# Moving the interleaved pieces of a side computation to other places among the vector engine's moves

## The chip, the cores and the metric

The kernel runs on one core of a Trainium2 chip. The metric is the time of one execution in device microseconds (us). Engines are named as in the profile: PE is TensorE (PEld its weight loads), DVE is VectorE, ACT is ScalarE, POOL is GpSimd.

## What is computed

For 16 batches of 256 tokens with 256 features, four blocks follow one another, each added to `x` with a gate `tanh(g)`. The reference, cut:

```python
x = x + tanh(g_xattn[0]) * L0_xattn(layernorm(x), ctx, ctx, ...)   # 16 heads, contextual positions (CoPE)
x = x + tanh(g_ffn[0])   * L0_ffn(layernorm(x), ...)               # 8 experts, top 2, and a shared one
x = x + tanh(g_xattn[1]) * L1_xattn(layernorm(x), ctx, ...)        # plain attention, 16 heads
x = x + tanh(g_ffn[1])   * L1_ffn(layernorm(x), ...)               # gated self-attention, 16 heads
# CoPE: gates = sigmoid(logits); pos = reversed cumsum of gates, at most 63
#       logits += table[floor(pos)] and table[ceil(pos)], weighted by the fraction of pos
# an expert: swiglu(h) = min(h0, 7) * sigmoid(1.702 * min(h0, 7)) * (clip(h1, -7, 7) + 1), h = (x w1 + b1) * (x w3 + b3)
```

## The kernel before

Work is cut along two lines that share the engines. The **core** is the CoPE attention: one head of one batch in a slot `s`, 256 of them. The **side** is all the rest of a batch (the end of the CoPE block, the experts, plain attention, gated attention), written for each engine as a generator that yields after each of its 110 pieces. A third generator, **ahead**, prepares the core's projections for the next batch. A batch's side starts 20 slots after its core and takes 16 slots and a bit. With q = (s - 20) mod 16, the entry `PLAN[q]` says which pieces slot q takes. Below, "slot q" is meant in this sense. Slots with core and side work together are there for 15 batches (the last of these lacks q = 12 and up), the 16th batch's side runs alone at the end.

There is no dynamic scheduler: every engine runs its instructions in the order in which they were issued, and semaphores make it wait.

- **`core_vector`** (DVE), slot s: six masks (L722), `rises` (L697), then six predicated moves (L731), number n = 0 to 5, each of which needs the one before it; then the scan of positions for the next head (L689), the scan of steps (L749), and two reductions (L755). The second string of a `PLAN` entry names the places at which side pieces stand on DVE: "1" is after move 1, "4" after move 4, "5" after the scan L689, "6" after the reductions.
- **`core_scalar`** (ACT), slot s: a copy of `shift` (L570), the gates of the next head (L539, L542), its scores (L549), the exponentials of an earlier head (L581); then the F pieces of the side; the copy of the transposed probabilities (L597); the M pieces; `slope` (L605, after DVE's last move), `shift` (L558, after the scan L689); ahead pieces; the L pieces.
- **`core_tensor`** (PE), slot s: F pieces, the transposes of the probabilities (L275), the raw scores of head s + 2 (L351), M pieces, the table product of head s + 1 (L453, which needs `slope`), ahead pieces, L pieces.
- **`core_pool`** (POOL), slot s: after DVE's masks and `rises` four operations on whole 128 x 512 tiles in SBUF, back to back: L632, L636, L642, L646. Then its own side pieces, as many as the slot has places.

The letters F, M, L in the first string of a `PLAN` entry count the pieces at these positions on PE and ACT. Both strings are written so that PE is one piece ahead of DVE in slots 1 to 6.

The pieces that the change touches:

- Experts: for expert e, piece 4 + 2e is `gate_part(e)` on DVE (two products u from PSUM and `h`, L962, then the minimum L973) and piece 5 + 2e is `linear_part(e)` with `accumulate(e - 1)`: two products L962, the clip L978, `eg = (eth + 1) * eg` (L980), `a = (el + 1) * eg` (L983), two accumulations L989. On ACT, piece 5 + 2e is `tanh` of the minimum (L903), then the two halves of `h` (L882) that L962 of the same piece on DVE reads. On PE it is the two products `up` (L810) and `down(e - 1)` (L823).
- Piece 27 (plain attention) and piece 71 (gated attention) stack the query parts: four stacks on PE (L330), each copied by ACT (`copy_stacks`, L337). PE goes on to stack 2 only when ACT has copied stack 0, and so on. The scores of the 16 heads, pieces 28 to 43 and 72 to 87 (L351), need all four. On DVE a reduction (L1273) takes the row maxima of two heads at a time.

What L980 and L983 read and write:

```python
nc.vector.tensor_scalar(k.el, k.u[:, 1], -LIMIT, LIMIT, ALU.max, ALU.min)             # L978
nc.vector.scalar_tensor_tensor(k.eg, k.eth, 1.0, k.eg, ALU.add, ALU.mult)             # L980
nc.vector.scalar_tensor_tensor(k.a[:, e % 2], k.el, 1.0, k.eg, ALU.add, ALU.mult)     # L983
```

`el`, `eth`, `eg`, `u` and `a` lie in SBUF. L962 and L989 have one input in PSUM and one in SBUF, the moves work on PSUM with masks in SBUF.

Of the kernel before, what the change touches and what calls it, by code (L numbers as in the profile page):

```python
# [39 lines left out]
F = 256  # L40
# [63 lines left out]
LAG = 4  # L104
AHEAD_PLACE = 3
LATE = (10, 11)
MAXIMA = (4 * "F" + 12 * "M" + 4 * "L", "0" + 8 * "4" + 12 * "5")
VALUES = (6 * "F" + 5 * "L", 11 * "5")
PLAN = [("FMM", "346"), ("FFML", "245"), ("FFL", "145"), ("FFL", "455"), ("FFL", "145"), ("FFML", "4455"),
        ("FFL", "4456"), ("FFMLL", "1346"), MAXIMA, VALUES, ("FFFML", "00066"),  # L110
        ("FFMM", "0346"), ("FMML", "046"), MAXIMA, VALUES, ("FFFML", "00066"), ("FF", "13")]
AHEAD = [1, 1, 1, 1, 1, 1, 0, 0, 2, 1, 1, 1, 2, 1, 1, 1]
G = B * H
SLOTS = G + H + LAG + 1
# [2 lines left out]
def side_plan(s):  # L117

    b, q = divmod(s - H - LAG, H)
    rest = PLAN[H] if q == 0 and 1 <= b <= B else ("", "")  # L120
    new = PLAN[q] if 0 <= b < B else ("", "")
    return rest[0] + new[0], rest[1] + new[1]
# [1693 lines left out]
```

How the kernel before makes its waits and increments, by code:

```python
    def step(ins, wait=True):  # L170
        count[0] += 1
        ins.then_inc(sem, 1)
        if wait:
            eng.wait_ge(sem, count[0])
        return count[0]
# [16 lines left out]
        @block.sync  # L192
        def _(sp):
            n = 0
            for g, group in enumerate(groups):
                for src, destinations, _ in group:
                    rows = len(destinations)
                    sp.dma_start(k.stage[:, n:n + rows, :], src.rearrange("(r p) n -> p r n", p=P))\
                        .then_inc(sem[GROUP_LOADS[g]], 16)
                    n += rows
            for dst, src in small_loads:
                sp.dma_start(dst, src).then_inc(sem["loads"], 16)
            if small_loads:
                sp.wait_ge(sem["loads"], 16 * len(small_loads))
# [1 line left out]
        @block.tensor  # L206
        def _(pe):
            for n in range(len(blocks)):
                if n in after:
                    pe.wait_ge(sem[GROUP_LOADS[after[n]]], 16 * len(groups[after[n]]))
                if n >= 8:
                    pe.wait_ge(sem["evacuated"], n - 7)
                for c in range(NC):
                    last = nc.tensor.transpose(k.bank[n % 8][:, c * P:(c + 1) * P],
                                               k.stage[:, n, c * P:(c + 1) * P], k.ident[:])
                last.then_inc(sem["transposed"], 1)
# [13 lines left out]
        @block.vector  # L230
# [4 lines left out]
                if view == "parity":  # L235
                    firsts += 1
                    dve.wait_ge(sem["first"], firsts)
                    for par in range(2):
```

## Time and profile before

| what | value |
|---|---|
| time, median of 3 runs | 4830.64 us (4817.24 to 4835.23) |
| the profiled execution's own time | 4817.24 us |
| its span, first to last instruction | 4815.5 us |
| busy: PE, DVE, ACT, POOL | 69%, 81%, 50%, 29% |
| mean granted TensorE clock | 0.756 |
| first and last start of the core's masks (L722) | 170.5 and 4542.6 us |

The page of the profile gives the busy time of each engine. The timeline gives each group of equal instructions with its start and length, and in brackets the idle time of its engine before it, with what ended that idle time. A start can lie a little ahead of the end of the instruction before it, as the engine's pipeline overlaps them.

### The profile page before, as it was taken

The page shows a single profiled execution, that of the slowest core. Times are in us where ns is not written, and L with a number is a line of the kernel's source. Part 1 is how long each engine was busy: PE and PEld are TensorE (multiplying, and loading weights), DVE is VectorE, ACT ScalarE, POOL GpSimd, SP SyncE. Part 2 cuts the span into 40 slices and gives each one's busy share as a digit, 9 for nine tenths or more (in the row PEclk, how much of TensorE's full clock was granted, in tenths as well). Part 3 has the DMA queues.
Part 4 walks back from the last instruction along what each step waited for, and adds up shares of the span by engine and source line. Part 5 has one row for each costly group of instructions (what it writes and reads, how often), then busy time and mean ns, then how long its engine had stood idle before and what let it go on. Part 6 is the DMA issues. An engine that isn't in the chain of part 4 may idle for free.

```text
span 4815.5 us, 64497 instructions
## 1 busy us (share of the span) xinstructions
PE 3298.9 (69%) x21126; PEld 2192.7 (46%) x21126; DVE 3905.9 (81%) x8619; ACT 2416.4 (50%) x5505; POOL 1372.6 (29%) x1125
## 2 busy tenths in 40 slices
PE   3347677676767767676776767767676776767686
PEld 2126354453544536354453535445354453635363
DVE  3699788897888879788887978889798888988853
ACT  2454555545555555554545455555555545455432
POOL 0242322323232232232323232232323223232300
PEclk7558677686877769687786967769687776968787
DMA  4000000000000000000000000000000000000000
GB/s 132 13 1 5 1 12 1 12 1 1 12 1 12 1 10 3 1 12 1 12 1 3 10 1 12 1 12 1 1 12 1 12 1 12 1 1 7 1 8 3
DMA packets 42690, 40.92 MB, mean 8 GB/s; under 512 B 6468, under 2 KB 42342, under 8 KB 42360
## 3 DMA queue, kind: packets, MB, share of 16 engines
q1 hardware_dynamic: 42360, 36.85, 2.5%
q8 instruction: 167, 2.74, 0.2%
q14 instruction: 163, 1.34, 0.1%
HBM read 32.64 MB, written 4.19 MB: 8 GB/s over the span
## 4 chain that ended last, share of the span: by engine, by line
DVE 43%; PE 26%; issue 13%; ACT 13%; POOL 2%; DVEq 0%; POOLq 0%; ACTq 0%; DMA 0%; SPq 0%
DVE banks L731 9%; DVE u L962 4%; PE banks L810 4%; DVE masks L722 4%; DVE row_negmax L1273 4%; PE banks L366 4%; DVE c L689 3%; PE banks L288 3%; PE banks L297 3%; DVE steps L749 3%; PE banks L275 3%; PE banks L330 2%; DVE o L989 2%; DVE eg_eth L980 2%; ACT core_prob L581 2%
## 5 line engine op out<-in xcount | busy, mean ns | idle before, releaser
L731 DVE COPY_PREDICATED banks<-masks,banks 128x448 f32<-128x448 int16 (+5 forms) x1536 | 1030.6, 671 | 37.2
L632 POOL TENSOR_TENSOR steps<-slope,rises 128x512 f32<-128x512 f32 x256 | 301.5, 1178 | 2290.6 <-DVE masks L722 2175.5
L810 PE MATMUL banks<-xn,w 128*128 128x256 f16 x6912 | 872.8, 288 | 94.2 <-DVE u L962 47.1
L810 PEld LDWEIGHTS banks<-xn,w 128*128 128x128 f16 x6912 | 699.5, 103 | 261.5 <-DVE u L962 55.6
L689 DVE TENSOR_TENSOR_SCAN c<-gate,cap 128x514 f32<-128x514 f32 x256 | 371.5, 1451 | 63.2 <-POOL neg_rest L642 62.0
L1273 DVE TENSOR_REDUCE row_negmax<-banks 128x4 f32<-128x1024 f32 x256 | 297.3, 1216 | 141.6 <-PE banks L351 141.6
L722 DVE TENSOR_SCALAR masks<-shift 128x512 int16<-128x512 int16 x1536 | 334.6, 288 | 91.0 <-ACT shift L558 86.8
L642 POOL TENSOR_TENSOR neg_rest<-shift,c 128x512 f32<-128x512 bf16 x256 | 295.6, 1155 | 248.4 <-ACT shift L570 177.0
L823 PE MATMUL banks<-w,a 128*128 128x256 f32 x1152 | 287.5, 394 | 77.2 <-DVE o L989 75.4
L646 POOL TENSOR_TENSOR partial<-partial,core_scores 128x512 f32<-128x512 f32 x256 | 336.6, 1315 | 0.1
L882 ACT ACTIVATE h<-banks,b 128x256 f32<-128x256 f32 x576 | 239.6, 467 | 187.8 <-PE banks L810 187.1
L636 POOL TENSOR_TENSOR partial<-slope,neg_rest 128x512 f32<-128x512 f32 x256 | 324.9, 1269 | 0.0
L275 PE MATMUL banks<-ident,core_prob 128*128 128x128 f32 x1024 | 203.6, 333 | 163.3 <-ACT core_prob L581 151.9
L903 ACT ACTIVATE eg_eth<-eg_eth 128x512 f32<-128x512 f32 x144 | 90.7, 630 | 447.6 <-DVE eg_eth L973 447.5
L749 DVE TENSOR_TENSOR_SCAN steps<-keep,steps 128x512 f32<-128x512 bf16 x256 | 308.8, 1206 | 1.0
L962 DVE SCALAR_TENSOR_TENSOR u<-banks,b,h 128x256 f32<-128x256 f32 x576 | 249.5, 475 | 46.1 <-PE banks L810 27.1
L1123 PE MATMUL banks<-eg_eth,h 64*128 64x256 f16 x1024 | 261.9, 375 | 21.0 <-ACT small L1193 18.3
L453 PE MATMUL banks<-table,core_queries 64*128 64x256 f16 x512 | 119.0, 320 | 229.2 <-ACT slope L605 227.4
L823 PEld LDWEIGHTS banks<-w,a 128*128 128x128 f32 x1152 | 213.8, 196 | 121.4 <-DVE a L983 92.7
L351 PE MATMUL banks<-h,eg_eth 64*128 64x256 f16 x1024 | 157.1, 407 | 156.0 <-DVE row_negmax L1273 131.1
L1124 PE MATMUL banks<-small,pick 64*128 64x256 bf16 x1024 | 261.4, 377 | 0.0
L597 ACT ACTIVATE core_pT<-banks 128x512 f32<-128x512 f32 x256 | 153.4, 599 | 204.8 <-PE banks L275 204.6
(262 smaller groups left out, 7317.5 us busy)
## 6 DMA issues: line engine op xcount, KB each, us to landing
stage<-in_L_ffn_w SPq DMA_DIRECT2D x16, 512.0 KB, 5.5
ahead<-in_ctx SPq DMA_DIRECT2D x32, 128.0 KB, 2.2
ahead<-in_x SPq DMA_DIRECT2D x32, 128.0 KB, 2.4
u<-in_ctx SPq DMA_DIRECT2D x32, 128.0 KB
x<-in_x SPq DMA_DIRECT2D x32, 128.0 KB
out<-x SPq DMA_DIRECT2D x32, 128.0 KB, 1.8
stage<-in_L_ffn_w SPq DMA_DIRECT2D x8, 256.0 KB, 6.2
stage<-in_L_ffn_sw SPq DMA_DIRECT2D x2, 512.0 KB, 4.4
```

The costliest lines, as they stand in the source:

```text
L275: last = nc.tensor.transpose(bank[:, c * S + t * P:c * S + (t + 1) * P], src[:, t, c * P:(c + 1) * P], k.ident[:])
L632: nc.gpsimd.tensor_tensor(k.steps[:, g % 2], k.slope[:], k.rises[:, g % 2], ALU.mult)\
L636: nc.gpsimd.tensor_tensor(k.partial[:], k.slope[:], k.neg_rest[:], ALU.mult).then_inc(sem["core_steps"], 1)
L646: nc.gpsimd.tensor_tensor(k.partial[:], k.partial[:], k.core_scores[:, g % 3], ALU.add)\
L689: nc.vector.tensor_tensor_scan(k.c[:].rearrange(flat)[:, ::-1], k.gate[:].rearrange(flat)[:, ::-1], k.cap[:].rearrange(flat)[:, ::-1], 0.0 ...
L722: last = nc.vector.tensor_scalar(k.masks[:, n], k.shift[:, :, 0:S], b, None, ALU.bitwise_and)
L731: move = nc.vector.copy_predicated(tab[:, :, 0:S - b], k.masks[:, n, :, 0:S - b], tab[:, :, b:S])
L749: summed = step(nc.vector.tensor_tensor_scan(z.rearrange(flat)[:, ::-1], k.keep[:].rearrange(flat)[:, ::-1], z.rearrange(flat)[:, ::-1], 0 ...
L810: last = nc.tensor.matmul(k.bank[bank][:, f * S:(f + 1) * S], w[:, e, a, c, par, f * P:(f + 1) * P], k.x_parts[:, b, c, :], start=(n == 0) ...
L823: last = nc.tensor.matmul(k.bank[7][:, t * D:(t + 1) * D], k.a[:, e % 2, f, t * P:(t + 1) * P], k.w2[:, e, f, :], start=(f == 0), stop=(f ...
L962: nc.vector.scalar_tensor_tensor(k.u[:, par, f, :], k.bank[5 + m % 2][:, f * S:(f + 1) * S], k.b3[:, par, f, e:e + 1], k.h1[:, m % 2, f, : ...
L1273: nc.vector.tensor_reduce(k.row_negmax[:, :, h - 1:h + 1].rearrange("p t h -> p h t"), both, axis=AX.X, op=ALU.max, negate=True).then_inc( ...
```

## The change

It alters two constants, no instruction:

```diff
-MAXIMA = (4 * "F" + 12 * "M" + 4 * "L", "0" + 8 * "4" + 12 * "5")
+MAXIMA = (5 * "F" + 12 * "M" + 4 * "L", "0" + 8 * "4" + 12 * "5")
 VALUES = (6 * "F" + 5 * "L", 11 * "5")
-PLAN = [("FMM", "346"), ("FFML", "245"), ("FFL", "145"), ("FFL", "455"), ("FFL", "145"), ("FFML", "4455"),
-        ("FFL", "4456"), ("FFMLL", "1346"), MAXIMA, VALUES, ("FFFML", "00066"),
-        ("FFMM", "0346"), ("FMML", "046"), MAXIMA, VALUES, ("FFFML", "00066"), ("FF", "13")]
+PLAN = [("FMM", "346"), ("FFML", "245"), ("FFL", "135"), ("FFL", "135"), ("FFL", "135"), ("FFML", "1245"),
+        ("FFL", "1245"), ("FFML", "1346"), MAXIMA, VALUES, ("FFFML", "00066"),
+        ("FFMM", "0346"), ("FMM", "046"), MAXIMA, VALUES, ("FFFML", "00066"), ("FF", "13")]
```

On DVE, the places of the expert pieces in slots 2 to 6 change. On ACT, pieces 27 and 71 go from the end of slots 7 and 12 to the F position of slots 8 and 13; on PE the same strings leave them where they were, since nothing stands between the L of slot 7 (12) and the F of slot 8 (13).

## Rows read from the trace of the kernel before

**Rows 1.** The page's part 1: busy time and share of each engine.

```profile
PE 3298.9 (69%) x21126; PEld 2192.7 (46%) x21126; DVE 3905.9 (81%) x8619; ACT 2416.4 (50%) x5505; POOL 1372.6 (29%) x1125
```

**Rows 2.** What DVE waited for: total us, times, longest us.

```profile
DVE u L962 <- PE banks L810: 27.1, 28, 1.9
...
DVE u L962 <- ACT h L882: 16.9, 15, 1.1
```

**Rows 3.** Timeline, DVE, slot 2: a gate piece at place 1.

```profile
2111.80 1.30 DVE L722 TENSOR_SCALAR masks<-shift 128x512 int16<-128x512 int16 x6
...
2114.58 0.87 DVE L962 SCALAR_TENSOR_TENSOR u<-banks,b,h 128x256 f32<-128x256 f32 x2
2115.48 0.50 DVE L973 TENSOR_SCALAR eg_eth<-u 128x512 f32<-128x512 f32 x1
```

**Rows 4.** Timeline, POOL, slots 2 and 3.

```profile
2114.43 1.27 POOL L636 TENSOR_TENSOR partial<-slope,neg_rest 128x512 f32<-128x512 f32 x1
2115.87 1.13 POOL L642 TENSOR_TENSOR neg_rest<-shift,c 128x512 f32<-128x512 bf16 x1 [0.17 <-POOL partial L636]
...
2132.44 1.27 POOL L646 TENSOR_TENSOR partial<-partial,core_scores 128x512 f32<-128x512 f32 x1
```

**Rows 5.** Timeline, DVE, slot 3: pieces 9, 10, 11 at places 4, 5, 5.

```profile
2128.83 3.48 DVE L731 COPY_PREDICATED banks<-masks,banks 128x448 f32<-128x448 int16 x5
2132.22 0.87 DVE L962 SCALAR_TENSOR_TENSOR u<-banks,b,h 128x256 f32<-128x256 f32 x2
2133.12 0.87 DVE L978 TENSOR_SCALAR xT<-u 128x512 f32<-128x512 f32 x1
2133.91 0.68 DVE L980 SCALAR_TENSOR_TENSOR eg_eth<-eg_eth 128x512 f32<-128x512 f32 x1
2134.62 0.69 DVE L983 SCALAR_TENSOR_TENSOR a<-xT,eg_eth 128x512 f32<-128x512 f32 x1
...
2136.14 0.69 DVE L731 COPY_PREDICATED banks<-masks,banks 128x510 f32<-128x510 int16 x1
2136.74 1.22 DVE L689 TENSOR_TENSOR_SCAN c<-gate,cap 128x514 f32<-128x514 f32 x1
...
2138.76 0.43 DVE L973 TENSOR_SCALAR eg_eth<-u 128x512 f32<-128x512 f32 x1
2140.32 0.88 DVE L962 SCALAR_TENSOR_TENSOR u<-banks,b,h 128x256 f32<-128x256 f32 x2 [1.13 <-ACT h L882]
```

**Rows 6.** Timeline, DVE and POOL, slot 12: two inputs in SBUF on both.

```profile
2015.86 1.37 POOL L642 TENSOR_TENSOR neg_rest<-shift,c 128x512 f32<-128x512 bf16 x1 [0.17 <-POOL partial L636]
2016.27 1.50 DVE L1256 TENSOR_TENSOR u<-u,qe_row 128x512 f32<-128x512 f32 x1
```

**Rows 7.** Timeline, DVE and POOL, slot 7.

```profile
2203.75 0.77 DVE L1032 SCALAR_TENSOR_TENSOR x<-o,tanh_g,x 128x512 f32<-128x512 f32 x1
...
2204.14 1.36 POOL L642 TENSOR_TENSOR neg_rest<-shift,c 128x512 f32<-128x512 bf16 x1 [0.17 <-POOL partial L636]
```

**Rows 8.** Timeline, PE, start of slot 3: `down(1)`.

```profile
2126.89 1.46 PE L823 MATMUL banks<-w,a 128*128 128x256 f32 x6
```

**Rows 9.** Timeline, ACT, PE and DVE, slot 8.

```profile
2223.10 1.08 ACT L337 ACTIVATE eg_eth<-banks 128x512 f16<-128x512 f32 x2
...
2225.80 0.62 ACT L570 ACTIVATE shift<-shift 128x512 bf16<-128x512 int16 x1
...
2226.05 1.04 PE L351 MATMUL banks<-h,eg_eth 64*128 64x256 f16 x8 [0.78 <-ACT eg_eth L337]
...
2226.71 2.36 DVE L1273 TENSOR_REDUCE row_negmax<-banks 128x4 f32<-128x1024 f32 x2 [3.57 <-PE banks L351]
...
2229.42 1.12 PE L275 MATMUL banks<-ident,core_prob 128*128 128x128 f32 x4 [2.33 <-ACT core_prob L581]
...
2231.58 2.36 DVE L1273 TENSOR_REDUCE row_negmax<-banks 128x4 f32<-128x1024 f32 x2 [2.52 <-PE banks L351]
```

**Rows 10.** Timeline, ACT, slot 13: the first two copies of the query stacks.

```profile
2025.13 1.08 ACT L337 ACTIVATE eg_eth<-banks 128x512 f16<-128x512 f32 x2 [1.02 <-PE banks L330]
```

## The prediction

> **What bounds the kernel now.** I read first the page's busy times: DVE is busy 81% of the span, the others 69% and less [rows 1], and what DVE still waits for is spread over many lines. So the time is the length of DVE's own list of instructions plus its idle gaps, slot by slot. The timeline of DVE bears this out: in slots 2 and 3 its instructions stand against one another but for one gap of 1.13 us [rows 3, 5]. Reordering can therefore win idle gaps only, and it can lose in two ways: through new gaps, and through instructions that get longer because of what runs beside them. For the second I read the timelines of DVE and POOL side by side.
>
> **What a place costs on DVE.** Some DVE instructions get longer when a POOL operation runs. The clip L978 takes 0.43 us where POOL is idle (so does L973), but 0.87 in slot 3 at place 4: it was issued at 2133.12, POOL's L646 ended at 2133.71, and L978 ended at 2133.99, 0.28 after it [rows 4, 5]. The minimum of slot 2 did the same: L636 ended at 2115.70, L973 at 2115.98 [rows 3, 4]. With two inputs in SBUF, L1256 took 1.50 and ended 0.54 after POOL's L642 (2017.77 and 2017.23) [rows 6]. The block is mutual: while L1032 ran on DVE, POOL's L642 took 1.36 and not 1.13, and ended 0.98 after it [rows 4, 7]. L1032 is of the kind of L980 and L983 (scalar_tensor_tensor, two inputs in SBUF), which is why I let these two block and be blocked as well. L962 has one input in PSUM and is 0.87 for two whether POOL runs or not [rows 3, 5].
>
> The Trainium skill says the same as a rule (SBUF — State Buffer, Who interferes with whom): a VectorE instruction in a 2-port mode or with two SBUF inputs shares a port pair with a GpSimd instruction that reads SBUF, and the one that issues first holds it for the whole instruction. By that rule L980 and L983 block like L1256, which speaks against this change, and the sum below comes out; if the rows' tensor_tensor were the only kind with two inputs to block, the sum would be that of the third rival.
>
> POOL's four operations lie, in every slot, right behind the masks. From the slot's start (2111.80) L636 ends at 3.90, L642 lies from 4.07 to 5.20, and L646 follows to some 6.4 [rows 3, 4]. Place 1 begins at 2.78 (2114.58) [rows 3], in the midst of them. Place 4 comes three moves of 0.70 later, about 4.9 into the slot, so that there only the clip still meets POOL.
>
> **Linear pieces at place 1.** Slots 3, 5 and 6 get a linear piece (9, 15, 19) there that stood at place 4. Step by step from the slot's start: u at 2.78, L978 issued at 3.68 (0.90 later, as in rows 5), it ends 0.28 after L636, at 4.18. L980 is issued 0.08 before that end [rows 5], at 4.10. POOL's L642 has begun at 4.07 and runs to 5.20. L980 ends 0.54 later, 5.74. L646 was waiting; it is 0.14 longer than L642, so by the 0.98 of [rows 7] it ends 1.12 after L980, at 6.86. L983, issued at 5.77 (0.03 after L980's end, as it needs the result), ends at 7.40, and the next move starts 0.83 after that (2136.14 against 2135.31 [rows 5]), at 8.23. The piece takes 5.45 us. At place 4 it took 3.92 (2132.22 to 2136.14 [rows 5]). So +1.53 us in each of three slots, +4.59 a batch.
>
> **Gaps won.** In slot 3 pieces 10 and 11 stood side by side at place 5: the minimum ends at 2139.19, ACT must make tanh and h of it, and u starts at 2140.32 [rows 5]. It is 15 times in the run, 16.9 us [rows 2]. Now piece 10 is at place 3 and two moves and the scan lie between: −1.22 a batch (1.13 idle, and the 0.09 by which a next instruction usually starts early). In slots 5 and 6 the new order puts a minimum at place 2 and its linear piece at place 4, with two moves between. In a run the moves come every 0.70 (3.48 for 5), the last lasts 0.60 until the next kind starts [rows 5], so they cover 1.30 less 0.09, against the 1.13 that is needed: no gap, but a margin of 0.1 us only. The same holds for slots 2 and 4 (places 1 and 3). Each additional cut of a run of moves also saves that 0.10; there are five (one in slot 3, two each in 5 and 6): −0.50. Slots 2 and 4 only move a linear piece from 4 to 3, 0.7 us earlier, its clip then still behind or at the end of POOL's work: 0. DVE also waited 27.1 us for the product of the experts, up to 1.9 at once [rows 2]. With `down` fed earlier PE comes to its M piece earlier; I take 6 us of the 27 for the run, bounds 0 and 27.
>
> Are the inputs of place 1 there? They are PE's last piece of the slot before. `down(1)` ended at 2128.35 [rows 8], DVE will want it only at the accumulations after place 1 of slot 3, past 2134. Behind the longer pieces are the last move, ACT's `slope` and `shift` and PE's table product. They slip with DVE in slots 5 and 6, by more than the length of a linear piece, as one goes from behind the last move to ahead of it. So PE's L pieces and ahead pieces end in the next slot; place 1 there is late enough by the above. POOL and SP get no piece moved: the number of places a slot has is the same.
>
> Sum on DVE: 4.59 − 1.22 − 0.50 = +2.87 a batch, times 15 = +43; −6 for PE: **+37 us**.
>
> **Query stacks later on ACT.** Call C the start of ACT's first two copies of the query stacks, 2223.10 in slot 8. Before, the scores came at C + 2.95, DVE's first reductions at C + 3.6 (after 3.57 idle), ACT's core block (L570 to the exponentials) began at C + 2.70 and released the transposes at C + 6.32, 3.62 later and the second pair of reductions 2.16 after those, at C + 8.48 [rows 9]. Now the core block goes first: copies at C + 3.5 (the 3.62 less some 0.1 of signalling), scores at C + 6.45, first reductions C + 7.1 to 9.5, transposes right behind the scores (1.04 long) at C + 7.5, second pair at C + 9.7. So the first wait grows by 3.5, the second shrinks by 2.3, **+1.2 us** in slot 8, 15 times: +18. All that follows in the slot hangs on DVE's maxima, so nothing gives it back. In slot 13 ACT stood idle 1.02 us for the stacks [rows 10], which the core block now fills: +0.2, 14 times: +3. What is queued behind on ACT is the copy of the probabilities, which finds its transposes later too. Bounds: 0, if other waits swallow it, and 3.5 each in slot 8, if the second wait does not shrink (+53). I take +21, since each of its terms is a difference of starts in one slot.
>
> **Sum.** 37 + 21 = +58 us: 4817.24 + 58 = 4875 against the profiled execution's own time. This execution lies 13 us below the median of the three; from the median it would be 4889. I forecast 4882.
>
> **Rivals.**
> 1. *DVE gets in before POOL* at L980: its issue is 0.03 us behind that of L642. Then L980 ends at 4.78, L642 at 5.76, L983 at 6.30, the next move at 7.13: the piece takes 4.35, +0.43. DVE: 3 × 0.43 − 1.72 = −0.43 a batch, −6; with −6 and +21: +9, 4826 to 4840, no change that shows. For it: the margin. Against: L642's start is tied to L636's end (0.17 after), L980's too (0.20 after), so the order should be the same every time. It decides at 0.03 us.
> 2. *The stacks cost nothing*: 4817 + 37 = 4854, up to 4868.
> 3. *Faster*: L980 and L983 do not block. Then L980 ends at 4.78, L983 at 5.50, the move starts at 6.33, the piece takes 3.55, −0.37; −1.11 − 1.72 = −2.83 a batch, −42; with −6 and +21: −27, 4790 to 4804. For it: in slots 1 to 7 no L980 is seen beside POOL. Against: POOL's 1.36 in [rows 7]. It decides on whether L980 shows 0.68 or 1.6 at place 1.
> 4. *The second wait in slot 8 does not shrink*, or a lower clock lengthens the PE work between (the scores x8 took 1.04, the transposes 1.12 [rows 9]): 35 us more, 4910 to 4924.
>
> **Chances.** The forecast 0.58, rival 1 0.13, rival 2 0.12, rival 3 0.08, rival 4 0.09. A measurement of this kernel can tell about 0.5%, 24 us, from no change. The forecast, rivals 2 and 4 lie over it: slower 0.79; rival 1 is the same, 0.13; rival 3 faster, 0.08. The range that leaves out no more than rivals 1 and 3 is 4840 to 4915.
>
> **What would show it.** In the timeline of slots 3, 5 and 6: L980 of the first piece at 1.6 us, L983 at 1.6, L646 at 1.7 and the next move 8.2 into the slot; slots 5 and 6 longer by 1.3 us each, slot 3 by 0.2; no idle DVE before u in slot 3. In slot 8, the first reduction after some 7 us of idle and the second after almost none. L980 at 0.68 everywhere, or slot 5 no longer than before, would prove the main step wrong; idle DVE before u at place 4 would be a cost that I left out.

## The result, and the profile after

The changed kernel takes 4904.78 us (median of 4 runs, 4898.19 to 4910.11). The kernel before, run beside it, takes 4828.89 us (4 runs, 4817.24 to 4835.23). The ratio is 1.0161, with an interval of 1.0140 to 1.0181: slower by 1.6%. The profiled execution of after took 4907.68 us, 90 more than that of before. The medians differ by 76, mainly since the profiled run of before was the fastest of its four (12 below its median; that of after is 3 above).

The page of after, its span and its part 1 (to be read against [rows 1]):

```profile
span 4906.0 us, 64542 instructions
...
PE 3332.2 (68%) x21126; PEld 2210.1 (45%) x21126; DVE 3975.6 (81%) x8619; ACT 2426.4 (49%) x5505; POOL 1394.9 (28%) x1125
```

DVE executes the same 8619 instructions, and they take 69.7 us more (3975.6 against 3905.9). The granted TensorE clock is 0.753 on average (0.756 before). The groups by line tell where DVE's 70 us are. Columns: busy us and mean ns of one, then the idle time before it. First before, then after:

```profile
L983 DVE SCALAR_TENSOR_TENSOR a<-xT,eg_eth 128x512 f32<-128x512 f32 x144 | 99.6, 692 | 5.0
L980 DVE SCALAR_TENSOR_TENSOR eg_eth<-eg_eth 128x512 f32<-128x512 f32 x144 | 98.3, 683 | 0.0
...
L978 DVE TENSOR_SCALAR xT<-u 128x512 f32<-128x512 f32 x144 | 81.6, 566 | 4.9
...
L1032 DVE SCALAR_TENSOR_TENSOR x<-o,tanh_g,x 128x512 f32<-128x512 f32 x16 | 12.3, 771 | 0.6
```

```profile
L983 DVE SCALAR_TENSOR_TENSOR a<-xT,eg_eth 128x512 f32<-128x512 f32 x144 | 142.0, 986 | 5.0
L980 DVE SCALAR_TENSOR_TENSOR eg_eth<-eg_eth 128x512 f32<-128x512 f32 x144 | 140.4, 975 | 0.0
L989 DVE SCALAR_TENSOR_TENSOR o<-banks,cw,o 128x256 f32<-128x256 f32 x288 | 125.0, 474 | 16.0 <-PE banks L823 16.0
...
L978 DVE TENSOR_SCALAR xT<-u 128x512 f32<-128x512 f32 x144 | 65.3, 453 | 4.9
...
L1032 DVE SCALAR_TENSOR_TENSOR x<-o,tanh_g,x 128x512 f32<-128x512 f32 x16 | 21.4, 1340 | 0.6
```

L980 and L983 grew by 42.1 and 42.4 us, L1032 by 9.1, the clip L978 shrank by 16.3. Together 77.3, a little more than all that DVE gained in busy time.

The timeline of DVE in slot 3 of after (it begins at 2165.13) shows the longer pair. It answers to [rows 5]:

```profile
2167.92 0.87 DVE L962 SCALAR_TENSOR_TENSOR u<-banks,b,h 128x256 f32<-128x256 f32 x2
2168.82 0.51 DVE L978 TENSOR_SCALAR xT<-u 128x512 f32<-128x512 f32 x1
2169.26 1.64 DVE L980 SCALAR_TENSOR_TENSOR eg_eth<-eg_eth 128x512 f32<-128x512 f32 x1
2170.93 1.64 DVE L983 SCALAR_TENSOR_TENSOR a<-xT,eg_eth 128x512 f32<-128x512 f32 x1
...
2173.39 1.40 DVE L731 COPY_PREDICATED banks<-masks,banks 128x496 f32<-128x496 int16 x2
```

POOL in the same slot, as [rows 4]:

```profile
2167.78 1.27 POOL L636 TENSOR_TENSOR partial<-slope,neg_rest 128x512 f32<-128x512 f32 x1
2169.22 1.13 POOL L642 TENSOR_TENSOR neg_rest<-shift,c 128x512 f32<-128x512 bf16 x1 [0.17 <-POOL partial L636]
2170.30 1.72 POOL L646 TENSOR_TENSOR partial<-partial,core_scores 128x512 f32<-128x512 f32 x1
```

L642 was issued at 2169.22, L980 0.04 us later, and L980 ends (2170.90) 0.55 after L642 (2170.35). Then L646 ends 1.12 after L980, and L983 0.55 after L646. The next move starts 8.26 into the slot (2173.39 less 2165.13).

Where the 90 us are, by slot: the sum over the batches of a slot's length after less before, with the mean length of one, all from the starts of the masks. "Over the run" is the sum over 15 batches (14 from slot 11 on).

| slot | before, us | after, us | difference over the run | forecast |
|---|---|---|---|---|
| 3 | 18.73 | 18.93 | +3.0 | +3 |
| 5 | 19.10 | 19.90 | +12.0 | +20 (+14 with the 6 of PE waits) |
| 6 | 17.53 | 18.80 | +19.2 | +20 |
| 7 | 17.31 | 18.47 | +17.5 | 0 |
| 8 | 26.21 | 27.15 | +14.0 | +18 |
| 10 | 15.79 | 17.03 | +18.6 | 0 |
| 13 | 21.32 | 21.25 | −1.0 | +3 |
| 15 | 15.92 | 17.21 | +18.0 | 0 |
| the other eight | | | −11.3 | 0 |

Most of the −11.3 stand in slots 11 (−5.1), 0 (−4.1) and 14 (−3.5); 11 and 0 follow 10 and 15.

**Slot 8** did on the three engines what was computed, in the batch shown. ACT, PE and DVE in the slot that begins at 2260.30, as [rows 9]:

```profile
2265.87 0.62 ACT L570 ACTIVATE shift<-shift 128x512 bf16<-128x512 int16 x1
...
2269.34 1.07 ACT L337 ACTIVATE eg_eth<-banks 128x512 f16<-128x512 f32 x2
...
2272.28 1.04 PE L351 MATMUL banks<-h,eg_eth 64*128 64x256 f16 x8 [0.78 <-ACT eg_eth L337]
...
2272.94 4.82 DVE L1273 TENSOR_REDUCE row_negmax<-banks 128x4 f32<-128x1024 f32 x4 [6.95 <-PE banks L351]
```

With C = 2265.87, the copies come at C + 3.47 and DVE's reductions at C + 7.07, all four without a gap, after one wait of 6.95 in place of 3.57 and 2.52.

The +14.0 of the table is a sum of two things. Slot 8 has a short and a long form in each of the kernels here. Of the first 14 batches (the 15th is shorter) 9 took 25.6 to 25.9 us before and 5 took 27.5; after, 11 took 26.7 to 27.1 and 3 took 28.5 to 28.7. In every kernel here the long form came exactly where the granted clock was at its low level one microsecond into the slot. The first 2.6 us of a short and of a long slot 8, both of before (columns: length, busy time and count of PE, PEld, DVE, ACT, POOL, granted clock, DMA share, GB/s):

```profile
2217.43:2220.03 2.60, 2.28 (x16) 1.51 (x15) 2.55 (x9) 0.83 (x3) 1.20 (x1) 1.00 0.02 6
2502.81:2505.41 2.60, 2.60 (x7) 2.13 (x7) 2.56 (x9) 0.00 (x0) 1.21 (x1) 0.50 0.00 0
```

The stacks cost 1.1 us in either form, some 17 us over the run, and two batches fewer in the long form gave some 3 back.

**Slot 7** was forecast unchanged and is not. DVE, POOL and PE there (the slot begins at 2240.99):

```profile
2245.51 0.88 DVE L989 SCALAR_TENSOR_TENSOR o<-banks,cw,o 128x256 f32<-128x256 f32 x2 [1.64 <-PE banks L823]
2246.42 1.54 DVE L1032 SCALAR_TENSOR_TENSOR x<-o,tanh_g,x 128x512 f32<-128x512 f32 x1
...
2246.14 1.27 POOL L646 TENSOR_TENSOR partial<-partial,core_scores 128x512 f32<-128x512 f32 x1
...
2239.01 3.78 PE L288 MATMUL banks<-ahead,wk_cope 128*128 128x256 f32 x8
2242.58 2.88 PE L823 MATMUL banks<-w,a 128*128 128x256 f32 x8
```

PE in the same place before (the slot begins at 2200.05):

```profile
2195.50 1.99 PE L288 MATMUL banks<-ahead,wk_cope 128*128 128x256 f32 x8
2197.98 1.97 PE L823 MATMUL banks<-w,a 128*128 128x256 f32 x8 [0.49 <-DVE o L989]
```

`down` of the last expert ended 0.10 before slot 7 (2199.95), and now ends 4.47 into it. Place 1 needs it at some 2.8. Two things add up: PE's group of eight ahead products begins at −1.98 and no longer at −4.55, since it stands behind the table product and that needs the last move, and the group and `down` take 3.78 and 2.88 us for 1.99 and 1.97, at a granted clock of 0.56 in this stretch (1.2 GHz for most of it) where before it was 1.00 (2.4 GHz). DVE waits 1.64 for it, and L1032 then meets POOL's L646 and takes 1.54 for 0.77 [rows 7]. This batch is one of the long ones, 19.31 us; in the others DVE waits 0.33 to 1.81.

The late order alone would not make DVE wait. In one batch of experiment 9, which has the same plan, the clock was 1.00 there (2.4 GHz), and so it was in one of experiment 11. In the first PE's group began at −2.20, and `down` ended 1.52 into the slot (L827 is L823; the slot begins at 2202.68):

```profile
2202.31 1.89 PE L827 MATMUL banks<-w,a 128*128 128x256 f32 x8
```

DVE did not wait, L1032 took 0.78, and the slot 16.98 us, no more than before. In the other the slot took 16.90. So the cost of slot 7 needs both, the later group and the low clock; two batches show it.

**Slots 10 and 15** keep to a few lengths in the kernels here: slot 10 mostly 15.8 to 16.0, 16.5, or 17.3 to 17.6 us, slot 15 mostly 15.4 to 16.1, 16.4 to 16.7, or 17.5 to 17.7. Slot 10 was over 17 us in 2 of 15 batches and is in 12 now, slot 15 in 0 of 14 and now in 9; "long" below means over 17. Engines by stretch, where the clock changes (columns as above), before, from slot 8 to the end of a slot 10 that begins at 2256.27:

```profile
2222.05:2252.65 30.60, 18.27 (x123) 9.56 (x115) 23.88 (x40) 16.05 (x36) 7.08 (x6) 0.50 0.00 1
2252.70:2256.00 3.30, 1.85 (x14) 0.95 (x12) 0.10 (x2) 3.27 (x7) 0.00 (x0) 0.98 0.00 0
2256.27:2266.40 10.13, 10.13 (x79) 4.34 (x76) 7.24 (x14) 7.01 (x17) 4.74 (x4) 0.50 0.00 1
2266.40:2272.07 5.67, 4.16 (x40) 2.21 (x36) 3.67 (x11) 3.66 (x8) 0.00 (x0) 0.99 0.01 3
```

and after, slot 10 beginning at 2300.26:

```profile
2264.75:2305.65 40.90, 26.98 (x172) 13.34 (x170) 29.39 (x54) 21.51 (x47) 9.46 (x8) 0.50 0.00 0
2300.26:2306.00 5.74, 5.74 (x38) 2.64 (x37) 5.57 (x13) 2.21 (x5) 2.39 (x2) 0.50 0.00 0
2306.00:2312.80 6.80, 3.33 (x52) 1.66 (x53) 3.49 (x4) 6.28 (x16) 2.35 (x2) 1.00 0.00 1
2312.80:2316.30 3.50, 3.50 (x23) 1.93 (x16) 0.65 (x4) 1.73 (x4) 0.00 (x0) 0.51 0.02 5
```

Before, the clock falls 4.6 us into slot 8, rises at the end of slot 9, 3.6 us ahead of slot 10, and falls again there; in slot 10 it is 0.50 (1.2 GHz) for ten microseconds and 0.99 (2.4 GHz) at the end, where DVE waits for PE's last products of the values. After, it falls at nearly the same point of slot 8 (4.4 us), but the rise at the end of slot 9 does not come: the low level goes on without a break to 5.4 us into slot 10. So it was in 12 of the 15 batches of after (the end of the low level lay 5.1 to 6.0 us into slot 10), while before the rise ahead of slot 10 came in 13 of the first 14. The two long slots of before are of another kind: that rise comes, and the clock is low again from 10.5 us on. In the slot shown, the next high level falls on a stretch in which PE mostly waits for ACT (3.33 busy of 6.80), and is gone when those last products run: 3.50 us of uninterrupted PE at 0.51. In this slot DVE's wait ahead of L1294 is 3.10 us; before it was 1.79. The scan L689 waits longer for POOL too (3.17 against 2.72). DVE's waits over the run, before:

```profile
DVE rsum L1294 <- PE banks L375: 115.5, 32, 17.8
...
DVE c L689 <- POOL neg_rest L642: 62.0, 28, 3.2
```

and after:

```profile
DVE rsum L1294 <- PE banks L375: 133.6, 32, 18.1
...
DVE c L689 <- POOL neg_rest L642: 82.4, 29, 3.2
```

### The profile page after: what moved, and what is told of

It reads as the page before. It is cut to its first block, busy times and chain, and to the rows that moved or that the text cites. A ratio compares the mean times of both kernels' runs of the same rounds, so it can differ in the third digit from the quotient of the medians.

```text
span 4906.0 us, 64542 instructions
## 1 busy us (share of the span) xinstructions
PE 3332.2 (68%) x21126; PEld 2210.1 (45%) x21126; DVE 3975.6 (81%) x8619; ACT 2426.4 (49%) x5505; POOL 1394.9 (28%) x1125
## 4 chain that ended last, share of the span: by engine, by line
DVE 42%; PE 26%; ACT 13%; issue 13%; POOL 2%; DVEq 0%; POOLq 0%; ACTq 0%; DMA 0%; SPq 0%
DVE banks L731 7%; DVE u L962 5%; PE banks L288 4%; DVE row_negmax L1273 4%; PE banks L366 3%; PE banks L275 3%; DVE masks L722 3%; PE banks L297 3%; DVE eg_eth L980 3%; DVE c L689 3%; DVE o L989 2%; PE banks L330 2%; DVE steps L749 2%; PE banks L810 2%; ACT core_prob L581 2%
## 5 line engine op out<-in xcount | busy, mean ns | idle before, releaser
L731 DVE COPY_PREDICATED banks<-masks,banks 128x448 f32<-128x448 int16 (+5 forms) x1536 | 1030.6, 671 | 36.6
L689 DVE TENSOR_TENSOR_SCAN c<-gate,cap 128x514 f32<-128x514 f32 x256 | 371.0, 1449 | 83.6 <-POOL neg_rest L642 82.4
L823 PE MATMUL banks<-w,a 128*128 128x256 f32 x1152 | 303.6, 411 | 85.3 <-DVE o L989 79.0
L646 POOL TENSOR_TENSOR partial<-partial,core_scores 128x512 f32<-128x512 f32 x256 | 361.4, 1412 | 0.1
L642 POOL TENSOR_TENSOR neg_rest<-shift,c 128x512 f32<-128x512 bf16 x256 | 293.5, 1146 | 219.6 <-ACT shift L570 144.5
L275 PE MATMUL banks<-ident,core_prob 128*128 128x128 f32 x1024 | 219.1, 353 | 98.5 <-ACT core_prob L581 87.1
L823 PEld LDWEIGHTS banks<-w,a 128*128 128x128 f32 x1152 | 227.0, 206 | 129.1 <-DVE a L983 82.6
L366 PE MATMUL banks<-a,v 128*32 128x256 f32 x768 | 158.5, 555 | 177.3 <-ACT xT L1206 177.3
L1123 PE MATMUL banks<-eg_eth,h 64*128 64x256 f16 x1024 | 260.9, 371 | 20.4 <-ACT small L1193 18.3
L330 PE MATMUL banks<-a,select 32*128 32x256 f16 x1024 | 130.9, 354 | 209.0 <-ACT eg_eth L337 113.6
L962 DVE SCALAR_TENSOR_TENSOR u<-banks,b,h 128x256 f32<-128x256 f32 x576 | 249.1, 473 | 21.7 <-PE banks L810 21.6
```

The lines of the kernel that those rows point to most:

```text
L275: last = nc.tensor.transpose(bank[:, c * S + t * P:c * S + (t + 1) * P], src[:, t, c * P:(c + 1) * P], k.ident[:])
L366: last = nc.tensor.matmul(bank[rows, group * S:(group + 1) * S], v[:, c, h * width:h * width + 32], pT[h % len(pT)][:, c, :], start=(c == ...
L646: nc.gpsimd.tensor_tensor(k.partial[:], k.partial[:], k.core_scores[:, g % 3], ALU.add)\
L689: nc.vector.tensor_tensor_scan(k.c[:].rearrange(flat)[:, ::-1], k.gate[:].rearrange(flat)[:, ::-1], k.cap[:].rearrange(flat)[:, ::-1], 0.0 ...
L731: move = nc.vector.copy_predicated(tab[:, :, 0:S - b], k.masks[:, n, :, 0:S - b], tab[:, :, b:S])
L823: last = nc.tensor.matmul(k.bank[7][:, t * D:(t + 1) * D], k.a[:, e % 2, f, t * P:(t + 1) * P], k.w2[:, e, f, :], start=(f == 0), stop=(f ...
```

## The experiments

All ratios are to the kernel before, run in the same series. Differences of slots are sums over the run between profiled executions, as in the table above. "Places" are the strings of slots 2 to 6 on DVE, "stacks" the move of pieces 27 and 71 on ACT.

**1. Only the places.** The strings of slots 2 to 6 are the new ones, the stacks stay.

```diff
-PLAN = [..., ("FFL", "145"), ("FFL", "455"), ("FFL", "145"), ("FFML", "4455"), ("FFL", "4456"), ("FFMLL", "1346"), ...
+PLAN = [..., ("FFL", "135"), ("FFL", "135"), ("FFL", "135"), ("FFML", "1245"), ("FFL", "1245"), ("FFMLL", "1346"), ...
```

> Only the new places on DVE (slots 2 to 6); pieces 27 and 71 where they were before. Theory (L980 and L983 at place 1 wait for POOL, and slot 7 gets longer because down(8) comes late and L1032 then meets POOL): slots 3, 5, 6, 7 longer by 0.2, 1.2, 1.3, 1.2 us as in the changed kernel, slot 8 as before (25.9), so some 53 us for the run, 4870, and up to 25 us either way from the TensorE clock in slots 9 to 15. Rival (the stacks carry the loss): less than 20 us over the kernel before.

Measured: 4880.27 us, ratio 1.0106 [1.0083, 1.0129]. Slots 3, 5 and 6: +3.0, +12.4, +19.2, as in the full change. Slot 7: +8.2, half of the 18 that was expected. Slots 10 and 15: +9.9 and +11.4, long in 5 of 15 and 5 of 14 batches. So the mechanism of L980 and L983 is in the places alone and has the computed size, 34.6 of 37 us, and there is more that was not in the sum.

**2. Only the stacks.**

```diff
-MAXIMA = (4 * "F" + 12 * "M" + 4 * "L", "0" + 8 * "4" + 12 * "5")
+MAXIMA = (5 * "F" + 12 * "M" + 4 * "L", "0" + 8 * "4" + 12 * "5")
...
-        ("FFL", "4456"), ("FFMLL", "1346"), MAXIMA, VALUES, ("FFFML", "00066"),
-        ("FFMM", "0346"), ("FMML", "046"), MAXIMA, VALUES, ("FFFML", "00066"), ("FF", "13")]
+        ("FFL", "4456"), ("FFML", "1346"), MAXIMA, VALUES, ("FFFML", "00066"),
+        ("FFMM", "0346"), ("FMM", "046"), MAXIMA, VALUES, ("FFFML", "00066"), ("FF", "13")]
```

> Only pieces 27 and 71 moved, places on DVE as before. Theory: slot 8 longer by 1.2 us, slot 13 by 0.2 at most, slots 2 to 7 as before, +14 to +20 us in all (ratio 1.003 to 1.004) unless the TensorE clock shifts in slots 9 to 15. Rival 1: nothing at all. Rival 2 (the stacks carry the loss): +50 us or more.

Measured: 4873.75 us, ratio 1.0096 [1.0074, 1.0119], some 45 us for 21 computed and 14 to 20 expected. Slots 2 to 7 stand where they were (slot 5 +2.6, slot 7 +0.8). Slot 8: +26.2, of which some 17 are the 1.1 us of the stacks and the rest comes from the long form, 11 of 14 batches for 5 before. Slot 10: +15.0, slot 15: +19.5, slot 13: −1.0. Slot 10 was over 17 us in 9 of 15 batches, slot 15 in 9 of 14. So the lengthening of slots 10 and 15 comes with the stacks too. The two parts measured apart are 51 and 45 us; together the change costs 76. They do not add up: slots 10 and 15 gained 21 and 35 us apart and 37 together, and slot 8 has its long form 11 times with the stacks alone and 3 times with both. Slot 7 goes the other way: +8.2 and +0.8 apart, +17.5 together.

**3. Slot 3 with "345" in place of "455"**, all else as before: the gap between pieces 10 and 11 goes, and the linear piece 9 stands at place 3.

```diff
-("FFL", "455")
+("FFL", "345")
```

> The kernel before with one edit: slot 3 takes its pieces at places 3, 4, 5 in place of 4, 5, 5, so that the minimum and the linear piece no longer stand side by side, and no piece stands at place 1. Theory: the gap of 1.13 us before u goes, nothing new meets POOL (the clip waits for L646 as before), slot 3 shorter by 1.2 us, -18 us for the run, ratio 0.996. Rival (separating the two pieces brings other waits): slot 3 stays at 18.7.

Measured: 4813.60 us, ratio 0.9966 [0.9947, 0.9986]. Slot 3 went from 18.73 to 18.01, −0.72 and not −1.2. At place 3 DVE's L980 meets POOL's L646. DVE in slot 3:

```profile
2126.79 0.43 DVE L978 TENSOR_SCALAR xT<-u 128x512 f32<-128x512 f32 x1
2127.13 1.75 DVE L980 SCALAR_TENSOR_TENSOR eg_eth<-eg_eth 128x512 f32<-128x512 f32 x1
```

and POOL:

```profile
2126.83 1.50 POOL L646 TENSOR_TENSOR partial<-partial,core_scores 128x512 f32<-128x512 f32 x1
```

Here the clip was issued 0.04 us ahead of L646 and keeps its 0.43, and L646 takes 1.50 for 1.27. L980 comes behind L646 and ends 0.55 after it. Both orders of issue are thus seen, each with the later one as the loser.

**4. The places, with POOL held back.** POOL's L642, in slots 3, 5 and 6, waits until DVE has written `a` of the linear piece at place 1.

```diff
+AT_ONE = {3: 2, 5: 5, 6: 7}
...
+            b, q = divmod(s - H - LAG, H)
+            if 0 <= b < B and q in AT_ONE:
+                pool.wait_ge(sem["ffn_a_ready"], NE * b + AT_ONE[q] + 1)
```

> As e1_places, but in slots 3, 5 and 6 POOL starts L642 only after L983 of the linear piece at place 1. Theory (the loss is the block between DVE and POOL): L980 0.68 and L983 0.69 at place 1, slot 3 1.9 us shorter than in e1_places, slots 5 and 6 too (17.1, 18.1, 16.9), 85 us less than e1_places, so below the kernel before: 4786, up to 25 us either way from the clock. Rival (place 1 loses by inputs from PE or ACT that are late): same as e1_places within 10 us, with idle DVE before u.

Measured: 4803.14 us, ratio 0.9939 [0.9917, 0.9961]: 0.6% faster than before, and faster than the places without the wait by 77 us; 4786, up to 25 either way, was expected. Slots 3, 5 and 6 lost 28.8, 26.7 and 27.7 us against experiment 1. DVE in slot 3 (L982, L984, L987 are L978, L980, L983 with the lines moved by 4):

```profile
2126.20 0.51 DVE L982 TENSOR_SCALAR xT<-u 128x512 f32<-128x512 f32 x1
2126.63 0.68 DVE L984 SCALAR_TENSOR_TENSOR eg_eth<-eg_eth 128x512 f32<-128x512 f32 x1
2127.35 0.69 DVE L987 SCALAR_TENSOR_TENSOR a<-xT,eg_eth 128x512 f32<-128x512 f32 x1
```

and POOL, where L646 is the old L642:

```profile
2128.21 1.13 POOL L646 TENSOR_TENSOR neg_rest<-shift,c 128x512 f32<-128x512 bf16 x1 [1.78 <-DVE a L987]
2129.29 1.27 POOL L650 TENSOR_TENSOR partial<-partial,core_scores 128x512 f32<-128x512 f32 x1
```

POOL idles 1.78 us and nobody misses it (the scan's waits for POOL are 67.1 us in the run and 69.7 in experiment 1); L980, L983 and POOL's two have their undisturbed durations. That is the proof by removal that POOL's operation, and nothing else at place 1, made L980 and L983 long. Against the kernel before the three slots gained 48.5 us (25.8, 14.3, 8.4), but the run only some 29 by the ratio: slots 7, 10 and 15 gave back 9.2, 13.3 and 8.4 in the profile. Slot 7 grew here though slot 6 is 0.56 us shorter than before: in every batch the last move ends 3.2 us ahead of slot 7, as in after, and 6.7 us ahead of it before. It is the order of the pieces that makes it late for the next slot, not the block.

**5. The changed kernel with slot 6 as before.**

```diff
-        ("FFL", "1245"), ("FFML", "1346"), ...
+        ("FFL", "4456"), ("FFML", "1346"), ...
```

> The changed kernel with slot 6 alone back at places 4, 4, 5, 6. Theory (slot 7 got longer because down(8) on PE came late after the longer slot 6): slot 6 back to 17.5 and slot 7 back to 17.3, no wait for down(8) and L1032 at 0.77, 35 us less than the changed kernel (4870). Rival (slot 7 pays for the stacks that left its end): only slot 6 comes back, -19 us, slot 7 stays at 18.5.

Measured: 4881.38 us, ratio 1.0110 [1.0093, 1.0127]. Against after, slot 6 lost 19.2 and slot 7 lost 16.8 (to 17.35 us). `down` and what follows on DVE at place 1 of slot 7 (the slot begins at 2227.90). PE:

```profile
2225.83 1.97 PE L823 MATMUL banks<-w,a 128*128 128x256 f32 x8 [0.20 <-DVE o L989]
```

and DVE:

```profile
2230.69 0.87 DVE L989 SCALAR_TENSOR_TENSOR o<-banks,cw,o 128x256 f32<-128x256 f32 x2
2231.60 0.79 DVE L1032 SCALAR_TENSOR_TENSOR x<-o,tanh_g,x 128x512 f32<-128x512 f32 x1
```

No wait for `down`, which runs at a granted clock of 1.00 again, and L1032 is short. So slot 7's cost comes from the string of slot 6: with the last move early, PE's group and `down` run before the slot and at the full clock. Slot 8 in turn took 13.9 us more than in after, in its long form in 12 of 14 batches, so that the run gained 27 in the profile and 23 by the medians for 35 expected.

**6. A delay of 5 us.** The kernel before, with seven reductions of no use to the output at the end of slot 2. The theory was that any shift against the clock's changes costs slots 10 and 15 their 1.7 us.

```diff
+            if s >= H + LAG and (s - H - LAG) % H == 2:
+                for _ in range(7):
+                    step(nc.vector.tensor_reduce(k.spare[:], z, axis=AX.X, op=ALU.max))
```

> The kernel before with seven more reductions on DVE at the end of slot 2 of every batch, into a tile that nobody reads (some 0.65 us each, +4.5 us a batch, +68 us for the run). Nothing is changed in slots 3 to 15. Theory (the 18 us that slots 10 and 15 each cost in the changed kernel are those of a TensorE clock that rises and falls at other points of the slot when the period of a batch changes): slots 10 and 15 get another length than 15.8 without any edit there, between 15.7 and 17.6 on the median, and the rest of the slots stays. Rival (they got longer by what the change does to their inputs): they stay at 15.8 and 15.8.

Measured: 4904.94 us, ratio 1.0172 [1.0148, 1.0195]. Slot 2: +75.6, the delay itself. Slot 10: +0.8, over 17 us in 1 of 15; slot 15: +5.5, over 17 in 1 of 14; slot 8: +9.8. Slot 8 has its long form in 11 of 14 batches. The theory falls in this form: 5 us later, slot 10 nearly always has its short length, and slot 15 is 15.8 to 16.7 us but once, with a median of 16.4 for 15.8.

**7. The same with two reductions**, a delay of 1.4 us.

```diff
+                for _ in range(2):
```

> As the run with seven, with two of them: +1.3 us a batch, +20 us for the run by instructions. Theory of the clock: slots 8, 10 and 15 move again, differently than with seven. Rival: they stay.

Measured: 4857.33 us, ratio 1.0056 [1.0039, 1.0074]. Slot 2: +21.5. Slot 10: +12.5 (over 17 us in 6 of 15), slot 11: +9.6, slot 15: +7.1 (3 of 14). So a small delay of the whole can lengthen these slots, by about half of what the stacks do. The rise of the clock ahead of slot 10 comes in all of the first 14 batches here, so its long slots 10 are of the second kind. It is a tendency, not the cause.

**8. The stacks with the delay of 5 us** (the diffs of 2 and 6 together), one execution. If the stacks act through a shift of the whole batch, the delay that left slots 10 and 15 short in 6 should leave them short here.

> Pieces 27 and 71 moved as in e2_stacks, and the seven reductions of e6_delay7 in slot 2, to see whether the lengths of slots 10 and 15 come from the period of a batch or from the stacks. Theory of the period: the median of slot 10 leaves 17.6 and goes to 15.8 to 16.5. Rival (the stacks shift PE's work in slots 8 to 10 against the points at which the clock changes, whatever the period): slot 10 and slot 15 stay at 17.5 and 17.6 on the median.

Measured: 4941.8 us. Slot 10: over 17 us in 10 of 15 (+16.8), slot 15 in 10 of 14 (+19.9), slot 8: +21.4, slot 2: +75.7. With the stacks moved the slots are long mostly, with this delay too, so the stacks do not act through the length of the batch. What the trace adds is the missing rise of the clock: of the first 14 batches none has it here ahead of slot 10, 2 have it in experiment 2 and 1 in after, but 13 in experiment 6. The places alone have it in 9 and experiment 4 in 6 only, though, so its loss does not come from the stacks only. What in PE's work of slots 8 and 9 takes the rise away stays open.

**9. The changed kernel with POOL held back** as in 4.

> The changed kernel, whole, and POOL starts L642 in slots 3, 5 and 6 only after L983 of the piece at place 1. Theory: the block is 77 us of the changed kernel as it was of e1_places, so 4905 - 77 = 4828, level with the kernel before within 0.5%, while its stacks still cost theirs. Rival (block and stacks overlap, so that taking one away gives back less): above 4850.

Measured: 4827.51 us, ratio 0.9974 [0.9959, 0.9989], for 4828 expected. Against after, slots 3, 5 and 6 lost 28.7, 26.3 and 27.5 us. So the block costs 82 us of the changed kernel's time in these slots. By the medians, each less that of the kernel before beside it, the two kernels are 83 us apart (+76 and −7), more than the whole loss: without it the change is a gain of 0.3%. Slots 7 (+16.7), 8 (+20.6), 10 (+12.9) and 15 (+13.6) stay longer than before. By the ratios of this and of experiment 4 (0.9974 and 0.9939) the stacks cost some 17 us here; with the intervals, between 0 and some 35.

**10. POOL's L646 ahead of L642**, all else before. The order brings L642, whose result nobody wants before the next scan, behind; the scan L689 of slots 10 and 15 then no longer runs beside POOL's last operation.

```diff
+        if 0 <= g < G:
+            pool.wait_ge(sem["core_steps"], 2 * g + 2)
+            nc.gpsimd.tensor_tensor(k.partial[:], k.partial[:], k.core_scores[:, g % 3], ALU.add)\
+                .then_inc(sem["core_partial"], 1)
+            pool.wait_ge(sem["core_partial"], g + 1)
...
-        if 0 <= g < G:
-            pool.wait_ge(sem["core_steps"], 2 * g + 2)
-            nc.gpsimd.tensor_tensor(k.partial[:], k.partial[:], k.core_scores[:, g % 3], ALU.add)\
-                .then_inc(sem["core_partial"], 1)
-            pool.wait_ge(sem["core_partial"], g + 1)
```

> The kernel before with one edit on POOL: L646 ahead of L642. In slots 10 and 15 the scan L689 of before begins 0.13 us after L646 and waits for it (2.23 us in place of 1.22). Theory of the block: with L646 done while POOL waits for ACT, the scan takes 1.22 there, slots 10 and 15 shorter by 1.0 us each, all other slots the same, -30 us (ratio 0.994), unless the clock takes some of it. Rival (the long scan is slow by itself): no change.

Measured: 4802.85 us, ratio 0.9947 [0.9933, 0.9961]. The groups by line show the scan at 1223 ns (1451 before, 371.5 us in all) and the wait ahead of L1294 at 141.7 us (116.3 before):

```profile
L689 DVE TENSOR_TENSOR_SCAN c<-gate,cap 128x514 f32<-128x514 f32 x256 | 313.1, 1223 | 98.6 <-POOL neg_rest L647 97.4 <-ACT gate L542 1.0
...
L1294 DVE RECIPROCAL rsum<-banks 128x16 f32<-128x16 f32 x64 | 16.2, 253 | 141.7 <-PE banks L375 141.0
```

58 us less of scans, and 35 us more of the scan's wait for POOL, which now delivers `neg_rest` last, and 25 us more at L1294. Slots 10 and 15 changed by −2.9 and +0.5 us, not by −15 each. The time came out as expected, by luck: the profiled runs differ by 15 us, in many small differences, the largest in slots 8 (−5.3) and 11 (−3.5). The shorter scan is off the path in slots 10 and 15: PE's products set their end, and in slot 10 the wait ahead of L1294 grew from some 1.65 us to 2.65.

**11. Experiments 4 and 10 together, and a like wait for L1256 in slot 12.** Both L646 and L642 stand behind the waits here.

```diff
+        if 0 <= b < B and q == 12:
+            pool.wait_ge(sem["gated_q_done"], b + 1)
```

> Candidate for a faster kernel: new places on DVE, stacks where they were, POOL's L646 ahead of L642 in all slots, and both of them in slots 3, 5 and 6 only after L983 and in slot 12 only after L1257. Theory: as e5_pool_waits (4803), and in slot 12 L1256 and L1257 fall from 1.50 and 1.64 to 0.69, 1.8 us a batch, -25 us, 4778. Rival (slot 12 is bound by PE and ACT behind it, so that DVE's gain comes back as idle time, as the gain of the swap did in slots 10 and 15): 4803.

Measured: 4827.46 us, ratio 0.9982 [0.9965, 0.9999]. L1256 (here L1262) went from 1458 to 751 ns and L1257 from 1578 to 692, yet slot 12 took 4.3 us more, not less. Slots 3, 5 and 6 keep their gain (48.2 us), and slots 7 (+18.8), 8 (+13.7) and 10 (+12.5) give 45.0 back. Two versions that are each 0.5% to 0.6% faster make one that is 0.2% faster, 4827 where 4778 was expected and 4803 by the rival.

**12. Experiment 10 with "445" in slot 3**: the gap of slot 3 taken away without a linear piece beside POOL.

```diff
-("FFL", "455")
+("FFL", "445")
```

> Swap of L646 and L642 and one edit of the plan: slot 3 at places 4, 4, 5 (the kernel before has 4, 5, 5), no piece at place 1. Theory: e9_pool_swap (4803) less the whole gap of 1.2 us in slot 3, where 3, 4, 5 won 0.7: slot 3 at 17.5, 4785. Rival: the gap only moves, slot 3 at 18.0 or more.

Measured: 4830.81 us, ratio 0.9985 [0.9967, 1.0003]. Slot 3 took 17.51 us, 1.22 less than before and exactly the forecast term, 18.3 in the run. Slots 8 (+15.6), 10 (+10.2) and 15 (+13.2) took it all: slot 8 has its long form in 12 of 14 batches, slot 10 is long in 6 and slot 15 in 6. The time is 28 us above experiment 10 and 46 above the 4785 expected.

## Why the prediction was right, and where not

The forecast was 4882 us, the range 4840 to 4915, and slower with 0.79. Measured: 4904.78. The direction and the main mechanism were right; the sum, 58 us, was 18 short of the medians' 76 and 32 short of the profiled runs' 90. Slots 7, 10 and 15, forecast at nothing, added 54 us, and the other slots took 11 back. That the time still fell in the range, whose upper end was set for another reason (rival 4, a slot 8 longer by another 35 us, up to 4924), is partly luck. Its steps:

- *L980 and L983 block and are blocked at place 1, +1.53 us a piece.* Right to 0.03: the next move starts 8.26 into slot 3 for 8.23 computed. L980 1.64, L983 1.64, L646 1.72 for 1.72. The Trainium skill's rule (SBUF — State Buffer, Who interferes with whom), that the first to issue holds the shared pair for its whole instruction, agrees with the trace: the order of issue, 0.04 us, decides, and 0.68 is back when POOL is held (experiments 4 and 9). With it rival 1 (DVE gets in first) and rival 3 (no block) fall. 44 of the 45 L980 at place 1 took 1.61 to 1.64, so L642 was the earlier every time but once.
- *Gaps won, −1.22 and −0.50 a batch.* Right: no idle DVE ahead of u in slots 3, 5 and 6, and 1.22 alone in experiment 12. The forecast for slots 3, 5 and 6 with the 6 us of PE waits was 37, the measured sum is 34.2. The waits for the experts' product went from 27.1 to 21.6 us, 5.5 of the 6.
- *"Place 1 there is late enough by the above."* Wrong: this is one of the two steps that failed. The prediction had seen that PE's ahead and L pieces would slip into the next slot, but checked place 1 against them only in slot 3, where nothing slips. In slot 7 DVE then waits for `down`, 14 us more in the run (L989 after: 16.0, before 2.2), and L1032 comes beside POOL for another 9.1. The slot grew by 17.5, so part of this was offset. Experiment 5 shows that slot 6's string is the cause, and the batch of experiment 9 with the full clock that the string alone does not do it: `down` then ends at 1.52, ahead of place 1. The stacks add nothing here by themselves (+0.8), but double the cost with the places (8.2 and 17.5; 9.2 and 16.7 with POOL held), where the low level of the clock reaches on average 2.4 us into slot 7 in the changed kernel and 1.9 with the places alone. Why it does is not shown.
- *Query stacks, +1.2 us in slot 8 and +0.2 in slot 13, 21 us.* The working was right (C + 3.47, C + 7.07, one wait), the slot 8 term measured 1.1 us a batch, some 17 for 18, and slot 13 −1.0 for +3. Slot 8 as a whole grew by 14.0 only, since its long form came in two batches fewer. The size was nevertheless wrong: alone the stacks cost 45 us (experiment 2), as the prediction took the rest of the batch for unchanged. "All that follows in the slot hangs on DVE's maxima" says nothing of the slots after it, and slots 10 and 15 lengthened by 36.6 us in the changed kernel, less 9.2 got back in the slots behind them. Rival 4 had a lower clock as its second half, but in slot 8. There it came with the stacks alone, some 9 us by the long form, and in the changed kernel it came two slots later.
- Together: 34.2 (slots 3, 5, 6) + 17.5 (slot 7) + 13.0 (slots 8, 13) + 36.6 (slots 10, 15) − 11.3 (the rest) = 90.0.

## What to carry to other kernels

When a piece is moved among the vector engine's instructions, look at what GpSimd does in the same microsecond before counting idle gaps: two-input operations in SBUF on both engines cost 0.96 us each here, 1.9 the pair, more than the 1.2 of the gap that was won, and a wait on GpSimd, which had time, turned the loss of 1.6% into a gain of 0.3% (0.6% with the places alone). Follow each moved dependency to the first consumer in the next slot, with the queue that stands ahead of it and its length at either level of the clock, and not only in the slot where nothing slips. In a kernel whose critical stages wait for TensorE at changing clocks, a local gain of 0.3% to 1% has to be measured in the whole: the three slots of experiment 4 gained 48.5 us and slot 3 of experiment 12 its computed 18.3, and other slots of the same batch gave 31 and all of it back.

## What the hardware showed that was not expected

- The block alternates through a run of operations: L642, L980, L646 and L983 each waited for the one before, though each of the two engines had only two of them. DVE's pair took 3.31 us from start to end (2169.26 to 2172.57) for 1.41 undisturbed (2126.63 to 2128.04).
- The scan L689 gets longer beside POOL as well: 1451 ns on average before, and 1223 with POOL's last operation moved away from it (experiment 10), which is its 1.22 us in slot 3 [rows 5].
- Slots 8, 10 and 15 have short and long forms, some 1.6 to 1.9 us apart, by where the stretches at full clock fall; slot 8 had its long form whenever the clock was low one microsecond into it. In the long slot 10 shown PE was busy for 3.33 of the 6.80 us at full clock only. How often each occurs differs between kernels whose work in these slots is the same: slot 10 is long in 0 (experiment 10), 1 (6), 2 (before), 4 (3), 5 (1), 6 (7, 12), 7 (4, 11), 8 (9), 9 (2), 10 (8), 11 (5) and 12 (after) of 15 batches. With the stacks moved the clock mostly does not rise at the end of slot 9, as it does before; why was not settled.
